# Group 0 of a fused attention and expert kernel in halves, the variance of z from squares on ScalarE, small steps on other engines, and new orders

**Trace summary.** The page is one execution under the profiler, slowest core; times in us unless marked ns, Lnnn a source line. Parts: engine busy times, 40 slices in busy tenths (PEclk is TensorE's granted clock), DMA queues, the critical chain, the costliest instruction groups (busy, mean ns, idle before and its releaser), DMA issues. The chain is left out here.

```text
span 125.9 us, 2053 instructions; the slowest of 8 cores (125.7 to 126.5 us)
## 1 busy us (share of the span) xinstructions
PE 116.5 (93%) x571; PEld 77.4 (61%) x571; DVE 101.5 (81%) x298; ACT 93.8 (74%) x218; POOL 77.9 (62%) x76
## 2 busy tenths in 40 slices
PE   5999999999987979997998999999999999999980
PEld 1667677584635737765754758676756576676750
DVE  3637888999999999999999979999979974479502
ACT  4105973976895389986779999587998999899910
POOL 4219856364733763289787544998318698856980
PEclk9999999999999999999999999999999999999999
DMA  3899980000000000000000020000020000002002
GB/s 102 199 290 298 351 270 14 3 0 0 0 0 0 5 0 0 3 0 0 0 3 0 5 83 0 3 0 0 3 83 5 0 0 0 0 0 83 0 0 83
DMA packets 2602, 5.93 MB, mean 47 GB/s; under 512 B 288, under 2 KB 544, under 8 KB 2592
## 3 DMA queue, kind: packets, MB, share of 16 engines
q1 hardware_dynamic: 2592, 5.82, 14.7%
HBM read 4.77 MB, written 1.05 MB: 46 GB/s over the span
## 5 line engine op out<-in xcount | busy, mean ns | idle before, releaser
L972 POOL TENSOR_TENSOR h_lo<-h,h_hi 128x512 fp32r<-128x512 f32 x32 | 42.3, 1337 | 22.6 <-ACT h_hi L678 22.6
L672 ACT ACTIVATE Z<-Z,t_col,s_col 128x512 f32<-128x512 f32 x32 | 23.7, 754 | 4.4 <-PE Z L536 4.3
L901 DVE TENSOR_TENSOR h<-Z,route 128x512 f32<-128x512 f32 x32 | 21.8, 685 | 5.1 <-ACT Z L672 5.0
L892 DVE SCALAR_TENSOR_TENSOR h_lo<-Z,h_hi 128x512 fp32r<-128x512 f32 x32 | 21.3, 683 | 3.0 <-ACT h_hi L666 2.9
L678 ACT ACTIVATE h_hi<-h 128x512 fp32r<-128x512 f32 x32 | 20.0, 637 | 3.5 <-DVE h L901 3.2
L666 ACT ACTIVATE h_hi<-Z 128x512 fp32r<-128x512 f32 x32 | 18.8, 598 | 0.8 <-PE Z L523 0.3
L533 PE MATMUL Z<-h_hi,e_hi 128*128 128x512 f32 x32 | 14.9, 466 | 1.1 <-DVE h L901 1.1
L412 PE MATMUL Y<-steady 128*128 128x512 bf16 x45 | 13.7, 434 | 1.5 <-DVE steady L698 1.5
L544 PE MATMUL Y<-h_hi,eo_hi 128*128 128x512 f32 x32 | 14.8, 461 | 0.0
L547 PE MATMUL Y<-h_lo,eo_hi 128*128 128x512 f32 x32 | 13.2, 412 | 0.5 <-POOL h_lo L972 0.3
L536 PE MATMUL Z<-h_lo,e_hi 128*128 128x512 f32 x32 | 12.9, 402 | 0.0
(11 more groups left out here) (151 smaller groups left out, 241.8 us busy)
## 6 DMA issues: line engine op xcount, KB each, us to landing
tok_in<-in_tok_dram SPq DMA_DIRECT2D x3, 384.0 KB, 10.7
xt<-in_xt_dram SPq DMA_DIRECT2D x4, 256.0 KB, 8.6
out_dram<-out_sb SPq DMA_DIRECT2D x4, 256.0 KB, 2.1
e1t<-in_e1t_dram SPq DMA_DIRECT2D x1, 512.0 KB, 8.8
e<-in_e_dram SPq DMA_DIRECT2D x1, 512.0 KB, 10.3
eo<-in_eo_dram SPq DMA_DIRECT2D x1, 512.0 KB, 11.5
packed<-in_pack_dram SPq DMA_DIRECT2D x1, 433.0 KB, 6.4
tok_in<-in_tok_dram SPq DMA_DIRECT2D x1, 256.0 KB, 2.7
```

What stands on the lines that cost most here:

```text
L672: act.activation(Z2[:, i % 2, :], Z2[:, i % 2, :], ACT.Relu, bias=t_col[:, 1, e:e + 1], scale=s_col[:, 1, e:e + 1]).then_inc(s.h2_relu_rea ...
L892: dve.scalar_tensor_tensor(h1_lo[d][:, :], Z1[:, i % 2, :], 0.0, h1_hi[d][:, :].bitcast(F32), ALU.max, ALU.subtract).then_inc(s.h1_lo_read ...
L901: dve.tensor_tensor(by_batch(h2[i % Q_DEPTH]), Z2[:, i % 2, :].rearrange("p (b q) -> p b q", q=C), route[g % 2][:, e, :].unsqueeze(1).broa ...
L972: pool.tensor_tensor(h2_lo[i % DEPTH][:, :], h2[i % Q_DEPTH][:, :], h2_hi[i % DEPTH][:, :].bitcast(F32), ALU.subtract).then_inc(s.h2_lo_re ...
```

**Starting point.**

| what | value |
|---|---|
| time, median of 3 runs | 130.09 us (128.89 to 131.16) |
| profiled execution, its own time | 128.8 us |
| spans of its cores | 125.7 to 126.5 us |
| TensorE matmul busy (slowest core's page) | 116.5 us, 93% |
| VectorE busy | 101.5 us, 81% |
| ScalarE busy | 93.8 us, 74% |
| GpSimd busy | 77.9 us, 62% |
| warm-up matmuls (45) | 13.7 us |
| granted TensorE clock | 0.993 to 1.0 on every core |

**Reference program.**

```
def ln(x): return (x - mean(x)) / sqrt(var(x) + 1e-5)        # over the 128 features
def gnn(h):                                                   # blocks of 64 positions
    Wh = h @ W
    e = leaky(Wh @ a, 0.2)
    scores = softmax(adj_block * e, axis=-1)                  # 64 x 64 per block
    out = scores @ Wh
    y = leaky(out @ W1 + b1, 0.01)
    y = leaky(y @ W2 + b2, 0.01)
    z = y @ W3 + b3 + out
    return (z - mean(z)) / sqrt(var(z) + 1e-5) * ln_g + ln_b
def ffn(x):                                                   # 8 dense experts
    w = softmax(mean(x, axis=0) @ Wr + br)                    # over the batch of 8
    h = relu(bn1(x @ W1[e] + b1[e]))
    h = relu(bn2(h @ W2[e] + b2[e]))
    return sum over e of w[e] * (h @ Wo[e] + bo[e])
x = x + gnn(ln(x))
x = x + ffn(ln(x))                                            # x is 8 x 2048 x 128, f32
```

**Patch.** Group 0 is worked in two halves of two chunks (parts 0 and 1; parts 2, 3, 4 are groups 1, 2, 3). For group 0 the transposed x no longer comes by DMA: TensorE turns the x in SBUF and ScalarE copies it. The dots with a go over a 128-column tile whose first column holds a. The leaky step of the factor is applied to the dots on ScalarE; the share tile is gone, and probs is written as two half-partition blocks of a zeroed tile. For groups 0 and 1 the variance of z comes from ScalarE squares with an accumulated sum. GpSimd takes the batch-norm folding, the eps additions, the shift, and the spread of groups 1 to 3; ScalarE takes the copy of the features. The last h2_lo is on VectorE, and the last output goes in two pieces. All four orders are new; TensorE's list has 9 warm-up matmuls instead of 45. Of the orders the first lines and the ends that changed are shown.

```diff
-PARTS = ((0, 0, 4), (1, 0, 4), (2, 0, 4), (3, 0, 4))
-X1N_ON_DVE = (0,)
+PARTS = ((0, 0, 2), (0, 2, 4), (1, 0, 4), (2, 0, 4), (3, 0, 4))
+X1N_ON_DVE = (0, 1)
+SQUARES_ON_ACT = (0, 1, 2)
+SPREAD_ON_POOL = (1, 2, 3)
+LAST_TILE = G * NE - 1
 
 
 def parts_up_to(g):
     return sum(part[0] <= g for part in PARTS)
+
+
+def place(i, chosen):
+
+    return sum(k <= i for k in chosen)
+
+
+SUMS_ON_DVE = tuple(p for p in range(len(PARTS)) if p not in SQUARES_ON_ACT)
+SPREAD_ON_DVE = tuple(g for g in range(G) if g not in SPREAD_ON_POOL)
...
             sp.dma_start(tok_in[0][:, 0:GB * P], tok[0][:, 0:GB * P]).then_inc(s.x0_landed, 16)
-            sp.dma_start(xt[0][:, :], xt_in[0]).then_inc(s.xt0_landed, 16)
             sp.dma_start(tok_in[0][:, GB * P:], tok[0][:, GB * P:]).then_inc(s.tok0_landed, 16)
             sp.dma_start(packed[:, PACK_FIRST:], pack[:, PACK_FIRST:]).then_inc(s.pack_landed, 16)
-            sp.dma_start(xt[1][:, :], xt_in[1]).then_inc(s.xt1_landed, 16)
+            sp.dma_start(xt[1][:, :], xt_in[0]).then_inc(s.xt1_landed, 16)
...
+                for piece in OUT_PIECES[g]:
+                    count += 1
+                    sp.wait_ge(s.out_ready, count)
+                    sp.dma_start(out[g][:, piece], out_sb[g][:, piece]).then_inc(s.out_landed, 16)
+            sp.wait_ge(s.out_landed, 16 * count)
...
+                if name == "x0_turn":
+                    pe.wait_ge(s.x0_landed, 16)
+                    pe.wait_ge(s.ident_ready, 1)
+                    for b in range(i * GB // 2, (i + 1) * GB // 2):
+                        mm = pe.transpose(X0_PSUM[i][:, columns(b)], x[0][:, b, :], ident[:, :])
+                    mm.then_inc(s.x0_turned, 1)
                 if name == "fdot":
                     g, chunks, cols, n = spot(i)
                     if i == 0:
                         pe.wait_ge(s.wa_ready, 1)
                     if g < 2:
                         wait_free(pe, f"a{i}")
-                    if chunks.start == 0:
+                    if chunks.start == 0 and g >= 1:
                         pe.wait_ge(xt_landed[g], 16)
+
                     for b in range(chunks.start, chunks.stop):
-                        to = bank("a", i)[:, b * P:b * P + 1] if g < 2 else DOTS_PSUM[:, (g - 2) * GB + b:(g - 2) * GB + b + 1]
-                        mm = pe.matmul(to, xt[g][:, columns(b)], wa_col[:, :], start=True, stop=True)
+                        at = (g - 2) * GB + b
+                        if g == 0 and b % 2 == 0:
+                            pe.wait_ge(s.xt0_ready, b // 2 + 1)
+                        to = bank("a", i)[:, columns(b)] if g < 2 else DOTS_PSUM[:, at:at + P]
+                        mm = pe.matmul(to, xt[g][:, columns(b)], wa_wide[:, :], start=True, stop=True)
...
+                if name == "xt0":
+                    half = slice(i * N // 2, (i + 1) * N // 2)
+                    act.wait_ge(s.x0_turned, i + 1)
+                    act.activation(xt[0][:, half], X0_PSUM[i][:, half], ACT.Copy).then_inc(s.xt0_ready, 1)
+
+                if name == "leaky":
+                    g, chunks, cols, n = spot(i)
+                    act.wait_ge(s.fdot_done, i + 1)
+                    act.activation(leaky[:, g * GB + chunks.start:g * GB + chunks.stop], by_chunk(bank("a", i))[:, chunks, 0],
+                                   ACT.Prelu, alpha=ALPHA).then_inc(s.leaky_ready, 1)
                 if name == "dots":
                     act.wait_ge(s.fdot_done, len(PARTS))
-                    act.activation(late_dots[:, :], DOTS_PSUM, ACT.Copy).then_inc(s.dots_ready, 1)
+                    act.activation(leaky[:, 2 * GB:], DOTS_PSUM[:, 0:2 * GB], ACT.Prelu, alpha=ALPHA).then_inc(s.dots_ready, 1)
+                if name == "square":
+                    g, chunks, cols, n = spot(i)
+                    act.wait_ge(s.z_done, i + 1)
+                    if g >= 2:
+                        act.wait_ge(s.x1_ready, parts_up_to(g - 2))
+                    for b in range(chunks.start, chunks.stop):
+                        done = act.activation(gained[g % 2][:, b, :], bank("z", i)[:, columns(b)], ACT.Square,
+                                              accum_out=square_sum[g][:, b:b + 1])
+                    done.then_inc(s.square_done, 1)
+                if name == "feat":
+                    act.wait_ge(s.feat_half_ready, i + 1)
+                    act.activation(feat_t[i][:, C:], feat_t[i][:, 0:C], ACT.Copy).then_inc(s.feat_ready, 1)
...
-                dve.wait_ge(aggr_done, p + 1)
-                dve.tensor_scalar(ve[k][g][:, chunks], mean_var[k][g][:, chunks, 1], LN_EPS, None, ALU.add).then_inc(ve_done, 1)
...
+                if name == "probs_zero":
+                    dve.memset(probs[0][:, :, :, :], 0.0)
+                    dve.memset(probs[1][:, :, :, :], 0.0).then_inc(s.probs_zero, 1)
...
                     if g < 2:
-                        dve.wait_ge(s.fdot_done, i + 1)
-                        dots = by_chunk(bank("a", i))[:, chunks, 0]
+                        dve.wait_ge(s.leaky_ready, i + 1)
                     else:
                         dve.wait_ge(s.dots_ready, 1)
-                        dots = late_dots[:, (g - 2) * GB:(g - 1) * GB]
                     dve.wait_ge(s.rstd_a_done, i + 1)
-                    dve.tensor_tensor(factor[g][:, chunks], dots, rstd["a"][g][:, chunks], ALU.mult).then_inc(s.factor_ready, 1)
+                    dve.tensor_tensor(factor[g][:, chunks], leaky[:, g * GB + chunks.start:g * GB + chunks.stop],
+                                      rstd["a"][g][:, chunks], ALU.mult).then_inc(s.factor_ready, 1)
+                    if i == 0:
+                        dve.wait_ge(s.tok0_landed, 16)
                     dve.wait_ge(s.factor_ready, i + 1)
-                    dve.scalar_tensor_tensor(factor[g][:, chunks], factor[g][:, chunks], ALPHA, factor[g][:, chunks], ALU.mult,
-                                             ALU.max).then_inc(s.factor_leaky, 1)
-                    if i == 0:
-                        dve.wait_ge(s.tok0_landed, 16)
-                    dve.wait_ge(s.factor_leaky, i + 1)
                     dve.tensor_tensor(scores[g][:, chunks, :], adj[g][:, chunks, :],
...
-                    if i == 0:
-                        dve.wait_ge(s.halves_ready, 2)
-                    dve.tensor_tensor(share[g][:, chunks, :], total[g][:, chunks].unsqueeze(2).broadcast_to([P, n, 2]),
-                                      halves[:, :].unsqueeze(1).broadcast_to([P, n, 2]), ALU.mult).then_inc(s.share_ready, 1)
-                    dve.wait_ge(s.share_ready, i + 1)
                     if g >= 2:
                         dve.wait_ge(s.probs_turned, parts_up_to(g - 2))
-                    dve.tensor_tensor(probs[g % 2][:, chunks, :, :],
-                                      scores[g][:, chunks, :].unsqueeze(2).broadcast_to([P, n, 2, C]),
-                                      share[g][:, chunks, :].unsqueeze(3).broadcast_to([P, n, 2, C]), ALU.mult
-                                      ).then_inc(s.probs_ready, 1)
+                    if i == 0:
+                        dve.wait_ge(s.probs_zero, 1)
+
+                    for k, own in enumerate((slice(0, C), slice(C, P))):
+                        done = dve.tensor_tensor(probs[g % 2][own, chunks, k, :], scores[g][own, chunks, :],
+                                                 total[g][own, chunks].unsqueeze(2).broadcast_to([C, n, C]), ALU.mult)
+                    done.then_inc(s.probs_ready, 1)
...
-                if name == "shift":
-                    g, chunks, cols, n = spot(i)
-                    dve.wait_ge(s.aggr_c_done, i + 1)
-                    dve.wait_ge(s.rstd_c_done, i + 1)
-                    dve.scalar_tensor_tensor(shift[g][:, chunks], mean_var["c"][g][:, chunks, 0], -1.0, rstd["c"][g][:, chunks],
-                                             ALU.mult, ALU.mult).then_inc(s.shift_ready, 1)
...
-                    dve.wait_ge(s.feat_half_ready, i + 1)
-                    dve.tensor_copy(feat_t[i][:, C:], feat_t[i][:, 0:C]).then_inc(s.feat_ready, 1)
...
+                if name == "h2_lo":
+                    dve.wait_ge(s.h2_hi_ready, i + 1)
+                    dve.wait_ge(s.y_done, i - DEPTH + 1)
+                    dve.tensor_tensor(h2_lo[i % DEPTH][:, :], h2[i % Q_DEPTH][:, :], h2_hi[i % DEPTH][:, :].bitcast(F32),
+                                      ALU.subtract).then_inc(s.h2_lo_last, 1)
...
-                    dve.tensor_tensor(out_sb[g][:, :], Y[:, :], residual[g][:, :], ALU.add).then_inc(s.out_ready, 1)
+                    for half in OUT_PIECES[g]:
+                        dve.tensor_tensor(out_sb[g][:, half], Y[:, half], residual[g][:, half], ALU.add).then_inc(s.out_ready, 1)
...
-                    pool.wait_ge(ve_done, i + 1)
+                    if k == "a":
+                        pool.wait_ge(s.aggr_a_done, i + 1)
+                    if k == "b":
+                        if i in SQUARES_ON_ACT:
```

(94 more changed lines are left out.)

183 lines of the change are left out of this document (84 added, 99 removed).

**Outcome.**

| what | before | after |
|---|---|---|
| time, median | 129.88 us (4 runs, 128.89 to 131.16) | 122.62 us (4 runs, 122.17 to 123.77) |
| profiled execution, its own time | 128.8 us | 123.77 us |
| spans of its cores | 125.7 to 126.5 us | 119.2 to 122.0 us |
| start of the first expert matmul, median core | 31.05 us | 28.6 us |
| from there to the first matmul of the last tile | 82.4 us | 79.6 us |

A forecast was written before the change was run, and what follows sets the result against it. The prediction took TensorE to bound the kernel once the experts run. Start 3.5, holes 1.2 and tail 1.3 made 6.0 us, less 1.0 for slow matmuls: 130.1 - 5.0 = 125.1 us, range 122.0 to 128.8.

The forecast's parts named there:

- start: From first factor to first expert matmul, a 23.0 us serial chain: group 0 in halves brings that matmul 3.5 us earlier.
- holes: TensorE's idle time from 35 to 40 us, VectorE full: variance, spread and feature copies leave VectorE, closing about 1.2 us.
- tail: Last two splits in line on GpSimd: the last moves to VectorE, 1.1 us less, plus 0.2 from the halved last output.
- slow matmuls: Matmuls run slow without warm-ups, as seven did at the start: 1.0 us taken off the gain.
- waits and the fuller ScalarE: Start chain: waits, semaphores and ScalarE's added steps keep back most of the near half that halving could take off long steps.
- the 1.1 us for making the last low part of h2 on VectorE: Tail: the last split, queued on GpSimd (1.29 and 1.25 us), runs on VectorE beside the other, about 1.1 us less.
- the halved output: End of the kernel: the last output in halves saves 0.2 us.
- The rival, 131.3 us: Start chain: 9 warm-ups leave TensorE slow, fuller ScalarE delays; gains but the tail eaten, 2.5 us more lost; no own chance.

**Why the prediction was right in direction and 2.5 us too high.**

The forecast was 125.1 us, the time is 122.62 us, inside the range of 122.0 to 128.8. Its places were right (start, holes, tail). The net of the start came out right by luck, and the holes and the tail were mis-sized in opposite directions: 1.6 us too little and 0.7 too much. These errors make up 0.9 of the 2.5 us; the rest lies outside the three stretches of the median core.

**Main cause.** The kernel is 7.26 us faster for two reasons, and either one taken away takes all of it. First, VectorE is relieved of the squares of z, three spreads and the copies of the features, in orders fitted to that: with these steps put back on VectorE alone the kernel took 130.6 us against 122.62, and the stretch from the first to the last expert tile grew from 79.6 to 86.4 us. Second, group 0 goes through its chain in halves: with group 0 in one part alone it took 129.88 us, and the first expert matmul began at 33.9 instead of 28.6 us. Each is about as large as the whole gain because other parts of the change cost time by themselves: 36 warm-up matmuls fewer made the kernel before 133.9 us, and the new orders without the relief made the middle 4.0 us longer.

**The middle: forecast 1.2 us of closed holes, measured 2.8 us (82.4 to 79.6).** This is the term that was missed most on the low side. The step took the variance, spread and feature copies off VectorE as closing part of the holes of one stretch, and never asked what the orders do. The runs give two opposed parts: the new orders, and what goes with them, without the relief have a middle of 86.4 us (+4.0), and the relief in them takes off 6.8. The converse was tried too: the three moves in the kernel before, with the orders kept and the moved steps at places of my choice, made the middle 90.3 us, 7.9 longer, with waits for ScalarE and GpSimd among the new ones. So as they were tried neither is worth anything without the other. Put back one by one, in one execution each, copies, spreads and statistics cost 2.7, 3.8 and 0.7 us of the middle. What a step costs depends on where it stands in VectorE's queue ahead of an h1_lo (the low part of h1) that TensorE waits for, and on whether it pushes another step of VectorE into one of GpSimd's. With the spreads back TensorE waited three times for an h1_lo, 3.1 us in all, and each time a step ahead of it had been held up beside GpSimd: four x1 steps took 3.77 against 1.20 us in the changed kernel, four others 2.96 against 1.76, and a step of 64x8 elements 1.36 against 0.23. For the copies and the statistics it is not shown which steps were held up.

**The start: forecast 3.5 us earlier, less 1.0 us for slow matmuls, measured 2.45 us (31.05 to 28.6).** The net of 2.5 is right, but by luck. The prediction took the warm-ups as filling of waits whose loss costs 1.0 us. With 36 of the 45 taken from the kernel before, and nothing else changed, the start came 3.85 us later: it moved to 34.9 us, with a granted clock of 0.50 to 0.52, the level of 1.2 GHz, from 10 to 20 us on seven cores; the eighth shows 1.00, but its eight matmuls of the mix took 2.04 us like the others', against 1.05 before. In the changed kernel that loss mostly doesn't occur, since the halves give TensorE more to do in 10 to 15 us: six of the eight cores were busy 3.27 to 3.92 of those 5 us and kept the granted clock at 1.00 until 20 us. With group 0 in one part and the same nine warm-ups, the eight were busy 1.33 to 1.92 us, and the clock of seven of them fell to between 0.50 and 0.58 in 15 to 20 us. Core 5 fell to 0.66 in 10 to 15 us after TensorE had waited 3.91 us for a transfer, and began its first expert matmul at 30.0 us; core 7, busy 3.25 us, fell to 0.68 in 15 to 20 us and began at 29.1. Put in a row: 31.05 before; +3.85 without the warm-ups; -1.0 for the other changes of the chain (33.9 with group 0 in one part); -5.3 for the halves; 28.6 after. Of the 5.3, about 2.4 are the shorter chain, as four cores began at 31.0 us where group 0 in one part got 18 more warm-ups, and about 2.9 the clock. (The median of all eight cores there was 32.05 us, which would put 3.45 us on the chain; on the four late cores a VectorE step ran into one of GpSimd's.) So the clock cost a net of 0.95 us, close to the 1.0 forecast, but as the difference of a loss of 3.85 and a return of 2.9 us that the forecast did not have. The forecast had also said that waits and the fuller ScalarE keep most of what halving seems to promise. The size bears it out, as halving alone took 2.4 us off a chain of 23; that it was ScalarE is not shown.

The Trainium skill, in TensorE: Matmul & The Clock Gate, section "What's actually happening", says that the gate has two states, 1.2 GHz when idle and 2.4 GHz when busy. The runs agree: the same eight matmuls took 2.04 us on a core at the lower level and 1.13 us on one at the higher.

**The tail: forecast 1.3 us, measured 0.6 us (12.45 to 11.85).** Putting it back alone gave 0.65 us. The mis-sized term is the 1.1 us for making the last low part of h2 on VectorE beside the one before it on GpSimd. It counted nearly all of the second split's 1.25 us as waiting, but TensorE has two passes of its own between the one that reads the first split and the one that reads the second. Before, these two began 1.14 us apart (120.67 and 121.81 us, core 0), after the change 0.81 (117.69 and 118.50, core 5), with no wait left. That is 0.33 us. The other 0.3 are a last pass that no longer waited and the halved output, forecast at 0.2 us; no run separates the two. VectorE's split took 1.42 us, twice the 0.68 us of its other 128x512 splits (those read one operand from PSUM, this one reads both from SBUF). It was over at 118.20 us all the same, ahead of the pass at 118.50, so its length cost nothing here.

The Trainium skill, in GPSIMD Engine Reference, section 1. Specifications, says that GpSimd shares its SBUF interfaces with VectorE and contends with its instructions that have two SBUF inputs. The traces agree: beside GpSimd's steps, the pair of probs took 2.35 instead of 0.85 us and the four x1 steps 3.77 instead of 1.20 us. The split's 1.42 us is in line with it, but no run has that split without GpSimd beside it.

**The rival, 131.3 us,** was that TensorE stays slow through the chain with 9 warm-ups. Its mechanism is real, as the kernel before with 9 of its 45 warm-ups took 133.9 us, and the changed kernel with group 0 in one part took 129.88 us, within 1.5 us of it. The halves are what kept it from happening.

**What stays open.** Start, middle and tail sum to 5.85 us, while the medians of the runs differ by 7.26 us. The spans of all executions on record that list them narrow this down: the median core took 126.25 us in the 25 of the kernel before and 119.97 in the four of the changed one, 6.3 us less; the slowest core stood 1.4 us above it before and 0.9 after; and 1.9 and 1.8 us lay outside the spans. What is left is the spread of the runs (before: 128.89 to 131.16 us). Why the slowest core stands out less after the change stays open. What the best orders for the relief alone, or the new orders tuned for whole groups, would give was not tried.

**What to carry to other kernels.**

Where every engine's order is written out, a step that is moved to another engine and the order around it are one change: measure them together, and do not price a move by its own duration. Before taking warm-up matmuls out, ask what keeps TensorE at work in the waits that they filled; splitting the first group of the serial chain did that here and shortened the chain as well. Two steps laid side by side save only what the engine behind them really waited. And when work is laid beside GpSimd to save time, look up what VectorE's instruction takes beside it, not what it takes alone.

**What the runs showed of the hardware.**

- The penalty on VectorE beside GpSimd was larger than twofold for some instructions: four 128x128 steps with two SBUF operands took 3.77 instead of 1.20 us, a pair of 64x256 steps 2.35 instead of 0.85 us, and a single 64x8 step 1.36 instead of 0.23 us. The longest x1 step took 1.38 us and the GpSimd split beside it 1.29, and the 64x8 step ended within 0.03 us of the split beside it. This looks as if such a step waits until GpSimd's instruction is over; no run tests that by itself. VectorE's h and h1_lo, which read from PSUM, kept their mean of 0.69 and 0.68 us in the changed kernel, although GpSimd was busy for 71% of the span. A copy of 128x64 from SBUF to SBUF, with one input, took between 0.19 and 1.21 us on VectorE and 0.24 to 0.28 us on ScalarE.
- The clock can fall on one core and hold on another that does the same: 0.69 and 0.50 against 1.00 and 1.00 in the two stretches from 10 to 20 us, with TensorE busy 1.87 and 1.89 of 5 us in the first. With it the first expert matmul went from 31.2 us to between 33.2 and 34.0 us on the five cores that differed in nothing else seen, and to 36.6 and 36.7 on two where the pair of probs also took 2.29 and 2.37 us.
- A granted clock of 1.00 in a row is not proof of full speed: in the kernel before with 9 warm-ups one core showed 1.00 from 5 to 25 us, while its eight matmuls of the mix took 2.04 us, as on the cores that showed 0.50. The duration of a known matmul tells.
